# Moving the steps of a top-2 choice, one reciprocal, one load and one normalization between slots and engines of a pipelined attention stage

### Which function is being tuned?

```python
Q = (x @ Wq.T).reshape(b, t, h, d)                      # h=16, d=8
latent_k, latent_v = x @ Wk_down.T, x @ Wv_down.T       # 64 wide
logits = einsum('bthl,bsl->bhts', einsum('bthd,hdl->bthl', Q, q_to_latent), latent_k) / sqrt(64)
attn = softmax(where(causal, logits, -1e30))
heads = einsum('bhtl,hld->bthd', attn @ latent_v, v_up)
x = layernorm(x + heads.reshape(b, t, h * d) @ Wout.T)  # "x1"
top, sel = top_k(x @ w_gate, 2); probs = softmax(top)
h = silu(x @ w1[e]) * (x @ w3[e]); y = h @ w2[e]        # for the 2 experts e of each token
out = layernorm(x + sum over the 2 experts of probs * y)
```

### What does the change do?

The choice runs as three pieces in three units of VectorE instead of one, and its later steps (ranks, rows, shares) move to later slots, with TensorE's counting and ScalarE's exponential. The reciprocal of the denominators moves from (2, 2) to (2, 4). The load of the k stack moves from (2, 0) to (1, 9). x1 is normalized by GpSimd at (0, 2) instead of by VectorE at (0, 2); VectorE waits for it before it writes the next mean and variance. The scatter starts two slots later, and its last two pieces fall into the next step. The padding of the first chunk is stored one step earlier in number, at the end of that step. The diff, without the unchanged surroundings:

```diff
                         store_recip(prev)
-                if b.num == B - 1:
-                    sp.wait_ge(s_padi, 1)
-                    for x in range(X):
-                        store_padding(0, x)
                 if b.exists:
...
                                          max_parts[G * TT * e:G * TT * (e + 1), p, :]).then_inc(s_nmd[nxt.buf], 16)
+                if b.num == B - 2:
+                    sp.wait_ge(s_padi, 1)
+                    for x in range(X):
+                        store_padding(0, x)
...
                 sp.wait_ge(s_o[u], 16 * len(range(u, B, RB)))
+
+        FIRST_SCATTER = 14
...
             def step(b):
-                prev, far, done = b.plus(-1), b.plus(2), b.plus(-2)
+                prev, far, done, late = b.plus(-1), b.plus(2), b.plus(-2), b.plus(-3)
                 if isinstance(b.num, int) and 0 < far.num < STACK:
...
                                            pattern=pattern, channel_multiplier=-1).then_inc(s_tri, 1)
-                    place = TRI * g + v - (TRI * QUADS - TT * TOP)
-                    if place >= 0 and done.exists:
-                        scatter(done, place)
+                    slot = TRI * g + v
+                    if slot >= FIRST_SCATTER and done.exists:
+                        scatter(done, slot - FIRST_SCATTER)
+                    if slot < TT * TOP - (TRI * QUADS - FIRST_SCATTER) and late.exists:
+                        scatter(late, TRI * QUADS - FIRST_SCATTER + slot)
...
                             last_part(g)
+                        if (g, v) == (0, 2) and done.exists:
+                            normalize_x1(done)
                         if (g, v) == (1, 4) and done.exists:
...
                 pool.tensor_tensor(headsT[:], numer[:], rden_all[:], ALU.mult).then_inc(s_ht, 1)
+
+            def normalize_x1(b):
+
+                pool.wait_ge(s_rs, b.num + 1)
+                for i in range(TT):
+                    last = pool.tensor_scalar(x1[:, b.num, i], x1[:, b.num, i], mean_var[:, i, 0:1],
+                                              rstd[:, i:i + 1], ALU.subtract, ALU.mult)
+                last.then_inc(s_x1, 1)
...
                     gate_logits(done)
-                if (g, k) == (1, 9) and done.exists:
+                if (g, k) == (2, 3) and done.exists:
                     count_ranks(done)
...
                             act.activation(qk_parts[w][:, 0, :], misc[:], ACT.Copy).then_inc(s_hi, 1)
-                        if (g, k) in ((1, 4), (2, 0)) and far.exists:
-                            load_stack(far, g - 1)
+                        if (g, k) in ((1, 4), (1, 9)) and far.exists:
+                            load_stack(far, int(k == 9))
                         if ob.exists and k == 1 and og % 2 == 0:
...
                             copy_x1T(done)
-                        if (g, k) == (1, 8) and done.exists:
+                        if (g, k) == (2, 0) and done.exists:
                             make_odds(done)
...
                 dve.wait_ge(s_rs, b.num + 1)
+                dve.wait_ge(s_x1, b.num)
                 for i in range(TT):
...
                 wait_apart(dve, s_st, 2 * b.num + 1, s_passed_dve)
+                wait(dve, s_x1, b.num)
                 for i in range(TT):
...
                             choose_largest(done)
+                        if (g, m) == (1, 3) and done.exists:
                             choose_index(done)
+                        if (g, m) == (1, 4) and done.exists:
                             choose_mark(done)
-                        if (g, m) == (2, 0) and done.exists:
+                        if (g, m) == (2, 1) and done.exists:
                             rank(done)
-                        if (g, m) == (2, 1) and done.exists:
+                        if (g, m) == (2, 2) and done.exists:
                             place_rows(done)
+                        if (g, m) == (2, 3) and done.exists:
                             place_shares(done)
-                        if (g, m) == (2, 2) and prev.exists:
+                        if (g, m) == (2, 4) and prev.exists:
                             invert_denominators(prev)
-                        if (g, m) == (0, 2) and done.exists:
-                            normalize_x1(done)
                         if (b.num, g, m) == (CHUNKS[0][1] + 1, 2, 3):
```

### Where does the old version spend its time?

The page is one execution under the profiler, slowest core; times in us unless marked ns, Lnnn a source line. Parts: engine busy times, 40 slices in busy tenths (PEclk is TensorE's granted clock), DMA queues, the critical chain, the costliest instruction groups (busy, mean ns, idle before and its releaser), DMA issues.

```text
span 1074.8 us, 23478 instructions
## 1 busy us (share of the span) xinstructions
PE 885.3 (82%) x7527; PEld 455.5 (42%) x7527; DVE 732.5 (68%) x1788; ACT 614.5 (57%) x1371; POOL 547.2 (51%) x714
## 2 busy tenths in 40 slices
PE   3568888889898888898988988888799999999870
PEld 1233334344343443343443434432366556666540
DVE  2475768887878788868887788765365645557753
ACT  1115657566566575655765666557455545555865
POOL 3103333564646545646465465464365775557642
PEclk9857989999889899988998989888999999999985
DMA  4435259364463554635636445111322332226545
GB/s 111 100 76 128 88 117 263 111 158 128 114 142 123 132 144 118 155 106 125 150 124 137 124 115 142 58 62 57 104 82 67 85 105 83 80 73 185 159 125 156
DMA packets 123446, 126.71 MB, mean 118 GB/s; under 512 B 22940, under 2 KB 103330, under 8 KB 120256
## 3 DMA queue, kind: packets, MB, share of 16 engines
q1 hardware_dynamic: 110528, 83.11, 26.9%
q10 hardware_dynamic: 4096, 25.17, 12.3%
q0 software_dynamic: 8704, 16.93, 4.7%
HBM read 59.66 MB, written 65.75 MB: 117 GB/s over the span
## 4 chain that ended last, share of the span: by engine, by line
PE 50%; DVE 11%; DMA 11%; ACT 9%; POOL 8%; issue 7%; SPq 3%; ACTq 1%; DVEq 0%; POOLq 0%
PE attn L765 10%; PE maxs L888 9%; DVE part_max L1195 7%; PE maxs L713 5%; PE score L906 5%; ACT probs L972 4%; PE score L688 4%; PE misc L830 4%; POOL expert_rows L627 3%; DMA denom<-heads 3%; DMA heads<-heads_out 3%; POOL probs L584 2%; PE maxs L899 2%; PE misc L808 2%; DMA parts_k<-k_parts 2%
## 5 line engine op out<-in xcount | busy, mean ns | idle before, releaser
L972 ACT ACTIVATE probs<-score 128x512 f32<-128x512 f32 x640 | 364.3, 598 | 269.2 <-PE score L688 257.4
L1195 DVE TENSOR_REDUCE part_max<-maxs 128x8 f32<-128x1024 f32 x320 | 386.9, 1219 | 151.4 <-PE maxs L740 148.1
L584 POOL TENSOR_SCALAR_AFFINE_SELECT probs<-probs 128x512 f32<-128x512 f32 (+1 forms) x320 | 175.6, 549 | 337.1 <-ACT probs L972 335.3
L688 PE MATMUL score<-q_stack,k_stack 51*128 51x512 bf16 (+3 forms) x1024 | 255.5, 318 | 28.3 <-ACT probs L972 22.2
L713 PE MATMUL maxs<-k_stack,q_stack 48*128 48x512 bf16 (+3 forms) x1024 | 226.2, 325 | 48.1 <-DVE part_max L1195 33.8
L765 PE MATMUL attn<-probs,v_aug 128*32 128x512 f32 (+3 forms) x2048 | 215.1, 496 | 3.7 <-DVE heads_out L1304 2.1
L653 POOL DMA_INDIRECT expert_results<-q_stack,res_to x144 | 141.8, 985 | 104.6 <-issue 53.1
L713 PEld LDWEIGHTS maxs<-k_stack,q_stack 48*128 48x128 bf16 x1024 | 73.7, 98 | 213.8 <-issue 116.3
L738 PE MATMUL maxs<-ahead,rows_of 64*128 64x256 bf16 (+1 forms) x640 | 159.9, 270 | 0.0
L888 PE MATMUL maxs<-w,k_stack 128*128 x288 | 154.2, 618 | 1.1 <-ACT k_stack L1024 1.0
L627 POOL DMA_INDIRECT expert_rows<-image,row_i x128 | 126.2, 986 | 26.2 <-issue 25.0
(11 more groups left out here) (159 smaller groups left out, 1063.8 us busy)
## 6 DMA issues: line engine op xcount, KB each, us to landing
heads<-heads_out SPq DMA_DIRECT2D x64, 256.0 KB
q_stack<-parts_q ACTq DMA_DIRECT2D x32, 384.0 KB, 5.5
k_stack<-parts_k ACTq DMA_DIRECT2D x32, 384.0 KB, 6.6
rows<-expert_rows SPq DMA_DIRECT2D x144, 65.0 KB
probs<-expert_results SPq DMA_DIRECT2D x32, 256.0 KB, 3.5
parts_q<-q_parts SPq DMA_DIRECT2D x16, 384.0 KB, 2.5
parts_k<-k_parts SPq DMA_DIRECT2D x16, 384.0 KB, 2.5
x<-_attn_hidden_states_dram SPq DMA_DIRECT2D x16, 256.0 KB, 3.1
```

The costliest lines, as they stand in the source:

```text
L584: pool.affine_select(out=blocks, in_=blocks, compare_op=ALU.is_ge, fill=0.0, base=0, pattern=pattern, channel_multiplier=-1).then_inc(s_tr ...
L688: return pe.matmul(bank[:, c0:c0 + T - P * j], ks[lo:lo + R, HP * g + pr, P * j:P * j + P], qs[lo:lo + R, HP * g + pr, P * j:T], start=sta ...
L972: act.activation(probs[:, g % 2, k, :], score[:, k % 2], ACT.Exp).then_inc(s_exp, 1)
L1195: dve.tensor_reduce(part_max[:, kind, :, at:at + 4], maxs[:, (g * MB + m) % 2].rearrange("p c (i t) -> p c i t", t=P), AX.X, ALU.max)\
```

### How fast was the old version?

| | before |
|---|---|
| median of 3 runs | 1078.66 us (1076.79 to 1081.05) |
| profiled execution | 1076.56 us, span 1074.8 us |
| mean granted TensorE clock | 0.911 |
| TensorE busy | 885.3 us (82%) |
| VectorE busy | 732.5 us (68%) |
| ScalarE busy | 614.5 us (57%) |
| GpSimd busy | 547.2 us (51%) |
| one batch in the middle of stage one | about 45 us |

### What did the forecast say?

TensorE (38 to 40 us busy) and VectorE (34 to 38) were taken to share the bound of a 45 us first-stage batch. Savings of 4 + 5 + 4 - 1 = 12 us gave 1067 us, range 1054 to 1079 us.

### Did it help?

The kernel now needs 2.5% more time.

The changed kernel takes 1103.74 us (median of 4 runs, 1103.09 to 1107.34), beside 1077.72 us for the kernel before: the ratio is 1.0247, with a 95% interval of 1.0209 to 1.0286. It is 26 us slower, where 12 us less was forecast.

A forecast was written before the change was run, and what follows sets the result against it.

The forecast's parts named there:

- 4 us from TensorE's wait for the marks: First stage, every batch: counting ranks in quad 2 removes TensorE's 9.4 us wait for the choice's marks; 4 us counted.
- 5 us from VectorE's wait for the denominators: First stage, five batches: the reciprocal two units later removes VectorE's 5.4 us idle for the denominators; 5 us counted.
- 4 us from x1's leaving VectorE: x1 normalization goes from VectorE to a GpSimd gap of 2.83 us; gain 4 us, about 0.3 us in each of 14 batches.
- 1 us lost on the way to headsT: Reciprocal some 2.5 us later, before headsT; two scatters no longer stand ahead on GpSimd, so 1 us of loss.
- The k load counts for nothing: Load of the k stack: issued only about 0.5 us sooner, so no gain counted.
- The way to the other side: Later reciprocal, its memory round trip and ScalarE's earlier k-part wait cost 1 us in each of 14 batches: 14 us, 1081 us.

### Why was the prediction wrong?

The main cause of the 26 us: the later slots of the choice. With all its steps put back, and the reciprocal, the k load, x1, the scatter and the padding left where the change put them, the kernel was within 0.3% of the one before (1086.65 us beside 1082.43 us, interval 0.9989 to 1.0067). The time is lost in slower matmuls: TensorE stands idle for 6.4 us per batch instead of 6.0, but is at half its clock (1.2 instead of 2.4 GHz) for 11.1 us instead of 6.6. Of 45.1 us per batch, 1.9 are new, and over 13 batches that is 24.5 us; another 3.5 us lie behind the last exponential.

Two places matter. In the changed kernel all of the 1.9 us stand in the first; the second alone is enough for as large a loss when the first is cleared, so they do not simply add up.

- **The end of quad 2.** The shares moved to unit (2, 3), the last but one of quad 2; behind the last one stand the reciprocal and the combination of the row maxima. VectorE then takes 4.58 us from unit (2, 3) to unit (3, 0) where it took 3.19 us (means of 13 batches); with the reciprocal put back it is still 4.46 us, and with the choice put back and the reciprocal left there 3.36 us, so the shares make the pile. TensorE stands still for about 1.2 us per batch at the first slot of quad 3, where it had been 0.3. Half clock in quad 3 rose from 3.3 to 6.6 us and quad 3 from 12.46 to 14.35 us. With ranks, rows and shares put early, at unit (2, 1), they were 1.5 us and 12.36 us.
- **The turn from quad 1 to quad 2.** With TensorE's wait for the marks gone, quad 1 reaches its last exponential 1.2 us sooner (7.91 instead of 9.14 us after its first), and TensorE stands still there instead, for 1.60 us per batch: 0.99 us end with ScalarE's exponential, whose queue is held by the k load until the last stored k part has landed, and 0.62 us with VectorE's reductions. That costs quads 1 and 2 nothing beside the kernel before (19.8 us in both). It does beside the kernel with the choice put back (19.1 us). A kernel that differs from that one only in TensorE's counting at (2, 1) instead of (1, 9), the exponential of the gap at (2, 0) instead of (1, 8) and the ranks at (2, 1) instead of (2, 0) took 1107.3 us beside 1083.84 us. TensorE waited for no marks in it and was idle for 1.75 us in one slot, 1.26 us of it behind VectorE's reductions and 0.48 us behind ScalarE, and quads 1 and 2 took 20.9 us. So the wait for the marks did not cost what its length says; that it kept the standstills apart is my reading, and no run shows it by itself.

The steps of the forecast:

- **4 us from TensorE's wait for the marks: wrong, and the most costly step.** The wait did fall from 9.4 to 0.5 us. I argued that only VectorE's order changes and not its amount of work, and took order as free or better. The order was the loss, for the work was moved to the end of quad 2, where VectorE now takes 4.58 instead of 3.19 us for the same two reductions and what stands between them.
- **5 us from VectorE's wait for the denominators: wrong.** It fell from 5.4 us to nothing, but with the reciprocal put back alone the kernel was as slow (1104.03 us beside 1082.43 us). VectorE's waits for TensorE grew from 116.8 to 167.8 us at the same time; time freed on it was not time on the path.
- **4 us from x1's leaving VectorE: wrong.** With x1 back on VectorE the kernel took 1112.4 us beside 1074.84 us, a ratio of 1.0337 whose interval (1.0263 to 1.0411) overlaps that of the change (1.0209 to 1.0286). That GpSimd had room for it was right: quad 0, where it stands, takes 10.95 us with it and 10.96 us without.
- **1 us lost on the way to headsT: right in its smallness only.** TensorE's wait for headsT even fell from 10.6 to 0.7 us, while GpSimd itself waited 21.9 us for the later reciprocals. The scatters do not explain the fall: with the choice put back, and reciprocal and scatters left as the change put them, TensorE waited 14.1 us for headsT, 3.5 us more than before.
- **The k load counts for nothing: right only for the kernel before**, where the load moved alone gave 1.0029 (0.9991 to 1.0067). In the changed kernel putting it back won 1.3 us per batch in quads 1 and 2 together and lost 0.3 us in quad 3, and the loss was still 2.1% (1097.8 us beside 1074.84 us).
- **The way to the other side** named a wait of ScalarE for the last k part, and that wait came (12.2 us in six batches). It was priced at 1081 us as a wait alone, together with the way to headsT. What failed there, as in the sum, is that a moved standstill was given no price in TensorE's clock: the same 7527 matmuls took 23.6 us more, and no term had that.

TensorE's clock was in the profile before, a mean of 0.911 with dips. Read afterwards, it was a sign: 0.4 us more of standstill per batch went with 1.9 us more of time.

What stays open: which arrangement of idle time lets the clock fall. Two kernels with equal idle time per batch (5.7 and 5.8 us) spent 10.3 and 5.0 us per batch at half clock; where the idle time lies is what differs, and no run isolates a rule. Also open is a part of the two kernels with ranks, rows and shares early. With the choice in one piece, only some 15 of 26 us lie in the 13 steps of the table; the rest lies before the third batch (4.0 us), in the last batch (2.5 us) and behind the last exponential (4.7 us). With it in three pieces it is 12 of 21 us, and 4.7 us are in the last batch, from its start to the last exponential (42.3 us, 37.6 us before); but the kernel with the whole choice put back took 42.6 us there and lost nothing.

Not tried is the k load put back together with the early ranks, rows and shares, which would clear both places at once, nor TensorE's counting moved by itself. The scatter and the padding were not tried alone, but they were in place in the kernel that was within 0.3% of before.

### What carries over to other kernels?

In a pipeline of many small steps on engines that execute in order, count the work between two neighbouring units on the engine that the matmuls wait for, slot by slot, before moving steps: the sum over a batch says nothing of a pile at one place. A short wait of TensorE that is taken away does not become time won when the next thing it meets (here a late reduction, and a stored part that lands some 6 us after its issue) has not moved; here the standstill came back in one piece. And where the granted clock is below 1 on average, price a standstill with the slower matmuls behind it, and look at the busy time of the same matmuls first: 23.6 us more of it for equal work told here in one line where the loss was.

### What did the runs show of the hardware?

The same `tensor_scalar` with two operations on 128x128 fp32 values takes 783 ns on GpSimd and 341 ns on VectorE, 2.3 times as long, and four of them took 3.13 us against 1.11 us: on GpSimd they do not overlap (3.13 us is four times 783 ns), on VectorE they do. The Trainium skill, page "GPSIMD Engine Reference", section "Engine selection", puts operations with two inputs at about twice as slow on GpSimd and calls those with one input "roughly line-rate"; this one has one tensor as its input and two values per partition, and the measured 2.3 decides.

Eight attention matmuls of 512 columns took 1.93 us at 1.2 GHz and 1.07 us at 2.4 GHz, 1.8 times as long. Standstills of 1.47 and 1.03 us at the start of one quad 3 were followed by a half-clock stretch; standstills of 0.57 and 1.03 us at the same place one batch later were not.
